# Normalising steps moved from VectorE to ScalarE and GpSimd, top-two operands moved to PSUM, and a longer ring for the scan of a macaron layer

**Profiler page.** One profiled execution on the slowest core, in us unless ns is written; L12 is line 12 of the kernel. 1 busy time (PEld: TensorE's weight loads), 2 busy tenths in 40 slices (PEclk: granted clock), 3 DMA queues, 4 the chain that ended last, 5 costly groups with the idle time before them and its releaser, 6 DMA issues. The chain is left out here.

```text
span 1020.1 us, 8185 instructions
## 1 busy us (share of the span) xinstructions
PE 761.7 (75%) x2296; PEld 316.3 (31%) x2296; DVE 747.1 (73%) x1343; ACT 472.0 (46%) x860; POOL 425.9 (42%) x348
## 2 busy tenths in 40 slices
PE   1665487769778867987798977887789679766837
PEld 0231233224333333333333432343333233232312
DVE  1430488769868887888878995898678887898632
ACT  1225353535365544645465637553565346433312
POOL 0000542574336533564257433753365335755300
PEclk9986597759799988999789978997899879957958
DMA  4201400140023200440035003320233002302002
GB/s 130 93 1 52 123 1 0 52 124 1 1 104 115 52 1 12 136 122 1 0 115 155 1 1 115 104 51 1 73 97 91 1 0 84 93 1 83 12 17 76
DMA packets 32957, 58.37 MB, mean 57 GB/s; under 512 B 6064, under 2 KB 15504, under 8 KB 32912
## 3 DMA queue, kind: packets, MB, share of 16 engines
q1 hardware_dynamic: 31760, 56.15, 19.0%
q10 hardware_dynamic: 1152, 1.70, 0.5%
HBM read 38.70 MB, written 2.36 MB: 40 GB/s over the span
## 5 line engine op out<-in xcount | busy, mean ns | idle before, releaser
L1021 POOL TENSOR_TENSOR pS<-hS,Crep 128x512 f32<-128x512 f32 x256 | 326.7, 1279 | 411.8 <-DVE hS L778 411.2
L778 DVE TENSOR_TENSOR_SCAN hS<-pA,bS 128x512 f32<-128x512 f32 x256 | 310.6, 1214 | 60.5 <-ACT pA L581 60.4
L414 PE MATMUL pA<-stk,rep_sel 128*128 128x512 f32 x256 | 160.9, 629 | 115.2 <-DVE hS L778 115.0
L581 ACT ACTIVATE pA<-pA,a_neg 128x512 f32<-128x512 f32 x256 | 166.5, 651 | 67.1 <-PE pA L414 66.5
L770 DVE TENSOR_TENSOR bS<-pU,Brep 128x512 f32<-128x512 f32 x256 | 173.5, 678 | 31.3 <-PE pU L423 30.8
L618 ACT ACTIVATE hid<-tS 128x512 f32<-128x512 f32 x144 | 90.6, 629 | 158.5 <-DVE tS L890 157.9
L395 PE MATMUL pAcc<-hid,w2T 128*128 128x512 f32 x288 | 153.5, 615 | 11.0 <-ACT hid L618 10.8
L414 PEld LDWEIGHTS pA<-stk,rep_sel 128*128 128x128 f32 x256 | 54.0, 211 | 239.2 <-DVE hS L778 197.6
L423 PE MATMUL pU<-stk,rep_sel 128*128 128x512 f32 x256 | 113.5, 444 | 12.4 <-DMA stk<-lo 12.4
L431 PE MATMUL pY<-pS,sum_sel 128*32 128x512 f32 x512 | 79.5, 697 | 14.0 <-POOL pS L1021 14.0
L389 PE MATMUL bank_w<-xnT_w,w1T 128*128 128x512 f32 x144 | 82.0, 653 | 9.0 <-DVE tS L890 8.3
(11 more groups left out here) (141 smaller groups left out, 825.9 us busy)
## 6 DMA issues: line engine op xcount, KB each, us to landing
wbc<-w_dram SPq DMA_DIRECT2D x64, 512.0 KB, 4.9
stk<-lo SPq DMA_DIRECT2D x64, 128.0 KB, 2.3
stk<-hi_dt SPq DMA_DIRECT2D x32, 128.0 KB, 2.3
stk<-hi_du SPq DMA_DIRECT2D x32, 128.0 KB, 2.3
x_in<-in_x SPq DMA_DIRECT2D x8, 256.0 KB, 6.9
out<-x SPq DMA_DIRECT2D x8, 256.0 KB, 2.6
hS<-in_rep_sel ACTq DMA_DIRECT2D x2, 256.0 KB, 7.3
w1T<-in_w1T ACTq DMA_DIRECT2D x2, 256.0 KB, 8.8
```

Of the source, the lines that this page charges most:

```text
L414: pe.matmul(pA[k % 2][:], rep_sel[:, s, :], stk[0][h][:, q, :], start=True, stop=True).then_inc(dtrep_ok, 1)
L581: act.activation(pA[k % 2][:], pA[k % 2][:], ACT.Exp, scale=a_neg[:, k:k + 1]).then_inc(dA_ok, 1)
L778: dve.tensor_tensor_scan(hS[k % 4][:], pA[k % 2][:], bS[k % 4][:], 0.0, ALU.mult, ALU.add).then_inc(h_ok, 1)
L1021: pool.tensor_tensor(pS[k % 8][:], hS[k % 4][:], Crep[p][:], ALU.mult).then_inc(p_ok, 1)
```

**Starting point.**

| | before |
|---|---|
| time, median of 3 runs | 1019.83 us (1018.96 to 1023.27) |
| profiled execution | 1022.07 us, span 1020.1 us, mean TensorE clock 0.866 |
| TensorE busy | 761.7 us (75%) |
| VectorE busy | 747.1 us (73%) |
| ScalarE busy | 472.0 us (46%) |
| GpSimd busy | 425.9 us (42%) |

**Computes.**

```python
def ffn(x):                       # E = 8 experts, top 2, D = H = 128
    logits = einsum('btd,ed->bte', x, gate_w)
    _, idx = top_k(logits + lb_bias, 2)
    w = sigmoid(take_along_axis(logits, idx)); w = w / (w.sum(-1) + 1e-6)
    hidden = square(relu(einsum('nd,ehd->neh', xf, w1)))
    moe = einsum('ned,ne->nd', einsum('neh,edh->ned', hidden, w2), onehot(idx) @ w)
    return moe + square(relu(x @ cfc.T)) @ cproj.T

def attn(x):                      # d_inner 256, 16 states, 4 taps
    out = rmsnorm(x, norm_w)
    x_branch, z = split(out @ in_proj_w.T)
    u = silu(causal_conv(x_branch, conv_w) + conv_b)
    dt_low, B, C = split(u @ x_proj_w.T)
    dt = softplus(dt_low @ dt_proj_w.T + dt_proj_b)
    h[t] = exp(dt[t] * A) * h[t-1] + dt[t] * u[t] * B[t];  y[t] = sum_n h[t] * C[t] + D * u[t]
    return rmsnorm((y * silu(z)) @ out_proj_w.T + x, norm_f_w)

x = x + 0.5 * ffn(layernorm(x))
x = x + attn(layernorm(x))
x = x + 0.5 * ffn(layernorm(x))
```

**Modification.** Three groups of edits. (1) The scan's ring: the dt product has one PSUM bank instead of two, ScalarE writes its exponential to one of four SBUF tiles (aS) instead of in place, TensorE replicates dt three steps ahead and ScalarE works two steps ahead; dt*u has three banks instead of two, and the product with B is written in place there instead of to SBUF. (2) The tiles first, ranked, we, gates, part of best and the sum of the top-two, and the residual sum rr, lie in free columns of the PSUM bank bank_w. (3) The normalised w input (xn_w) and the convolution's input (xm) are made by ScalarE from a bias and a scale; ln, which is needed only for the residual, is made by GpSimd. Step numbers of the side work are shifted with this.

```diff
         gap_ = {c: sb(f"gap_{c}", [P, TT]) for c in ("w", "x", "y")}
         lnv = {c: sb(f"lnv_{c}", [P, TT]) for c in ("w", "x", "y")}
-        nb_x = sb("nb_x", [P, TT])
...
-        first = sb("first", [P, GR, E])
         second = sb("second", [P, GR, E])
         mask = sb("mask", [P, GR, E])
         sig = sb("sig", [P, GR, E])
-        we = sb("we", [P, GR, E])
         sw = sb("sw", [P, TT, 2 * E])
-        best = [sb(f"best{i}", [P, GR]) for i in range(4)]
+        best_s = [sb(f"best{i}", [P, GR]) for i in range(2)]
         wsum = sb("wsum", [P, GR])
...
         stk = [[sb(f"stk{i}{h}", [P, 2, L], F32R) for h in range(HV)] for i in range(2)]
-        bS = [sb(f"bS{i}", [P, L]) for i in range(4)]
+        aS = [sb(f"aS{i}", [P, L]) for i in range(4)]
...
 
...
-        pU = [ps(f"pU{i}") for i in range(2)]
+        pA = ps("pA")
+        pU = [ps(f"pU{i}") for i in range(3)]
         pY = ps("pY")
         bank = {"w": ps("bank_w"), "x": ps("bank_x")}
         pAcc = ps("pAcc")
+
+        def top_tile(i):
+            return bank["w"][:, 64 + 64 * i:128 + 64 * i].rearrange("p (a e) -> p a e", e=E)
+
+        first, ranked, we, gates = (top_tile(i) for i in range(4))
+        best = [bank["w"][:, 384:384 + GR], best_s[0], bank["w"][:, 384 + GR:384 + 2 * GR], best_s[1]]
+        wsum_p = bank["w"][:, 384 + 2 * GR:384 + 3 * GR]
 
...
-        X_FIN, X_STACK = 11, 2
-        X_E = (1, 2, 4, 5, 6, 7, 8, 9, 10)
-        X_D = (2, 4, 5, 6, 7, 8, 9, 10, 11)
-
-        Y_LN, Y_NORM, Y_XM, Y_T = 11, 12, 13, 14
-        Y_TAP = ((15, 15, 15, 15), (16, 16, 16, 16))
-        Y_Z, Y_SILU, Y_XP = (15, 16), 16, 19
+        X_FIN, X_STACK = 10, 2
+        X_E = (0, 1, 2, 3, 4, 5, 6, 7, 8)
+        X_D = (1, 2, 3, 4, 5, 6, 7, 8, 9)
+
+        Y_LN, Y_NORM, Y_XM, Y_T, Y_RES = 10, 11, 12, 13, 14
+        Y_TAP = ((14, 14, 14, 14), (15, 15, 15, 16))
+        Y_Z, Y_SILU, Y_XP = (14, 15), 17, 19
...
-        W_ST, W_NORM, W_T, W_SWT, W_FIN = 8, 8, 9, 19, 1
+        W_ST, W_NORM, W_XN, W_T, W_SWT, W_FIN = 8, 9, 10, 11, 18, 1
...
-        GATE, TOP, TOP_SQRT, TOP_END = 10, 15, 17, 18
+        GATE, W_BIAS, TOP, TOP_SQRT, TOP_END = 12, 13, 14, 17, 17
...
         Y0_SLOT, SUM_LAG = 19, 5
+        A_PE, A_ACT = 3, 2
...
 
             def replicate_dt(n, k):
                 h, s, q = selected(k)
+                if k % (RG * CG) == 0:
+                    pe.wait_ge(stk_ok[h], n * 128 + 128)
                 g = n * NT + k
-                if later(g - 1):
-                    pe.wait_ge(h_ok, g - 1)
-                pe.matmul(pA[k % 2][:], rep_sel[:, s, :], stk[0][h][:, q, :], start=True, stop=True).then_inc(dtrep_ok, 1)
+                if later(g):
+                    pe.wait_ge(dA_ok, g)
+                pe.matmul(pA[:], rep_sel[:, s, :], stk[0][h][:, q, :], start=True, stop=True).then_inc(dtrep_ok, 1)
 
             def replicate_dtu(n, k):
                 h, s, q = selected(k)
                 if k % (RG * CG) == 0:
                     pe.wait_ge(stk_ok[h], n * 128 + 128)
                 g = n * NT + k
-                if later(g - 1):
-                    pe.wait_ge(b_ok, g - 1)
-                pe.matmul(pU[k % 2][:], rep_sel[:, s, :], stk[1][h][:, q, :], start=True, stop=True).then_inc(durep_ok, 1)
+                if later(g - 2):
+                    pe.wait_ge(h_ok, g - 2)
+                pe.matmul(pU[g % 3][:], rep_sel[:, s, :], stk[1][h][:, q, :], start=True, stop=True).then_inc(durep_ok, 1)
...
                 if "g" in parts and k == G_T:
                     pe.wait_ge(xn_ok["x"], mg + 1)
                     if "w" in parts:
-                        pe.wait_ge(rr_ok, mw + 1)
...
                         pe.wait_ge(ex_ok["x"], mg + 1)
                         pe.wait_ge(biased_ok["x"], mg + 1)
                     else:
...
                 for k in range(NT):
                     if k == 0 and n == 0:
                         replicate_dtu(n, 0)
+                        replicate_dt(n, 0)
                         replicate_dtu(n, 1)
-                        replicate_dt(n, 0)
-                    if k + 1 < NT:
-                        replicate_dt(n, k + 1)
-                    elif more(n):
-                        replicate_dt(n + 1, 0)
+                        replicate_dt(n, 1)
+                        replicate_dt(n, 2)
                     if k + 2 < NT:
                         replicate_dtu(n, k + 2)
                     elif more(n):
@@ -558,6 +564,10 @@
                     if k >= SUM_LAG and (k - SUM_LAG) % CG == 0:
                         state_sum(n, (k - SUM_LAG) // CG)
                     side_slot(k, n, p, parts)
+                    if k + A_PE < NT:
+                        replicate_dt(n, k + A_PE)
+                    elif more(n):
+                        replicate_dt(n + 1, k + A_PE - NT)
...
                 act.activation(dst, tmp, ACT.Exp, scale=-0.5).then_inc(ok, 1)
 
             def dA(n, k):
-                act.wait_ge(dtrep_ok, n * NT + k + 1)
-                act.activation(pA[k % 2][:], pA[k % 2][:], ACT.Exp, scale=a_neg[:, k:k + 1]).then_inc(dA_ok, 1)
+                g = n * NT + k
+                act.wait_ge(dtrep_ok, g + 1)
+                if later(g - 3):
+                    act.wait_ge(h_ok, g - 3)
+                act.activation(aS[k % 4][:], pA[:], ACT.Exp, scale=a_neg[:, k:k + 1]).then_inc(dA_ok, 1)
 
             def layer_rstd(c, m):
                 act.wait_ge(stats_ok[c], m + 1)
                 inv_sqrt(var_[c][:], lnv[c][:], rstd[c][:], lnv_ok[c], m, rstd_ok[c])
+
+            def scaled(dst, src, bias, scale, ok, m):
+                act.wait_ge(ok, m + 1)
+                for a in range(TT):
+                    last = act.activation(dst[:, a, :], src[:, a, :], ACT.Identity, bias=bias[:, a:a + 1], scale=scale[:, a:a + 1])
+                return last
 
...
-                            act.activation(nrm[:, a, :], rr[:, a, :], ACT.Square,
+                            act.activation(nrm[:, a, :], bank["w"][:, a * P:(a + 1) * P], ACT.Square,
...
+                    if k == W_XN:
+                        scaled(xn["w"], x2, nb["w"], rstd["w"], nb_ok["w"], mw).then_inc(xn_ok["w"], 1)
...
                     if k == G_NORM:
-                        act.wait_ge(nb_ok, mg + 1)
-                        for a in range(TT):
-                            last = act.activation(xn["x"][:, a, :], x_in[p][:, a, :], ACT.Identity, bias=nb_x[:, a:a + 1],
-                                                  scale=rstd["x"][:, a:a + 1])
-                        last.then_inc(xn_ok["x"], 1)
+                        scaled(xn["x"], x_in[p], nb["x"], rstd["x"], nb_ok["x"], mg).then_inc(xn_ok["x"], 1)
...
-                if "w" in parts and k == TOP:
+                if "w" in parts and k == W_BIAS:
                     gate_exp("w", use_w(mw, U_GATE), mw)
...
+                    if k == Y_XM:
+                        scaled(xm, x1[1 - p], nb["y"], s_y, nb_ok["y"], m).then_inc(xm_ok, 1)
...
                 for k in range(NT):
                     if k == 0 and n == 0:
                         dA(n, 0)
-                    if k + 1 < NT:
-                        dA(n, k + 1)
+                        dA(n, 1)
+                    if k + A_ACT < NT:
+                        dA(n, k + A_ACT)
                     elif more(n):
-                        dA(n + 1, 0)
+                        dA(n + 1, k + A_ACT - NT)
...
-                dve.tensor_tensor(bS[k % 4][:], pU[k % 2][:], Brep[p][:], ALU.mult).then_inc(b_ok, 1)
+                dve.tensor_tensor(pU[g % 3][:], pU[g % 3][:], Brep[p][:], ALU.mult).then_inc(b_ok, 1)
...
-                dve.tensor_tensor_scan(hS[k % 4][:], pA[k % 2][:], bS[k % 4][:], 0.0, ALU.mult, ALU.add).then_inc(h_ok, 1)
+                dve.tensor_tensor_scan(hS[k % 4][:], aS[k % 4][:], pU[g % 3][:], 0.0, ALU.mult, ALU.add).then_inc(h_ok, 1)
...
-                dve.tensor_scalar(mean[:], mean[:], -0.5 if c == "x" else 0.5, None, ALU.mult).then_inc(agg_ok[c], 1)
+                dve.tensor_scalar(mean[:], mean[:], -0.5, None, ALU.mult).then_inc(agg_ok[c], 1)
...
-            def normalise(c, src, dst, m, ok):
-                dve.wait_ge(rstd_ok[c], m + 1)
-                dve.wait_ge(stats_ok[c], m + 1)
-                for a in range(TT):
-                    last = dve.tensor_scalar(dst[:, a, :], src[:, a, :], mean_[c][:, a:a + 1], rstd[c][:, a:a + 1],
-                                             ALU.subtract, ALU.mult)
-                last.then_inc(ok, 1)
-
...
                 if part == 0:
                     if "g" in parts:
                         dve.wait_ge(biased_ok["x"], n + 3)
+                        dve.wait_ge(ex_ok["x"], n + 3)
                     if "w" in parts:
                         dve.wait_ge(biased_ok["w"], n)
+                        dve.wait_ge(ex_ok["w"], n)
                     dve.tensor_reduce(best[0][:, gs], bi, AX, ALU.max).then_inc(topk, 1)
                     dve.wait_ge(topk, done + 1)
...
```

(61 more changed lines are left out.)

**Effect.** Run time went down by 5.4%.

The changed kernel took 965.5 us (median of 4 runs, 962.3 to 966.8) against 1019.6 us for the kernel before; the ratio is 0.946, with a 95% interval of 0.942 to 0.949. That is 54 us less.

A forecast was written before the change was run, and what follows sets the result against it. The prediction took VectorE to bound the middle of each batch and TensorE's expert matmuls to be the closer limit outside it. Its sum was 1020 - 45 (VectorE) - 15 (ring) + 3 (start and end) = 963 us, range 935 to 1000.

The forecast's parts named there:

- VectorE bounds the middle of each sequence: Between 488 and 494 us VectorE, at layer normalisations and top-two, is busy 5.83 of 6 us and sets the limit.
- VectorE loses 67 us of work, 45 of them on the path: Normalising steps moved off VectorE save some 35 us, cheaper top-two steps about 32 us; 45 us of this shortens the run.
- Small steps are dear because VectorE waits for GpSimd at the SBUF, and a PSUM operand avoids it: In the top-two, same-sized small steps cost 0.21 or 0.8 to 1.0 us; PSUM operands save about 32 us of VectorE work.
- the dear ones: Top-two steps: three of 10.8, 10.7 and 8.9 us falling to 2.3 us each; with mask and reciprocal about 32 us saved.
- The two new products: Two tiny products per batch that come back to VectorE when the normalising steps leave it, about 3 us.
- The ring gives 15 us back: With dt matmuls three steps ahead, 15 us of the scans' 60.5 us of idle time for dA comes back.
- 3 us more for the serial start and end: Longer chains in the serial start and end, from work moved to ScalarE and GpSimd, cost 3 us.
- The strongest way to a slower time: TensorE stalls behind the longer-held dtu bank and single dt bank, 64 us, giving 1039 us; chance of slower 0.10.

**Why the prediction was right in its number and wrong in its sum.**

The forecast was 963 us, in a range of 935 to 1000, against 965.5 us measured. The sum behind it, 45 us from VectorE's lighter load and 15 us from the longer ring, against 3 us lost to longer chains at the start and end, is not what happened. The runs make it up as follows, each with the parts not named as in the kernel before:

| | time | difference |
|---|---|---|
| kernel before | 1020 us | |
| new step numbers, and the residual sum in PSUM | 963.2 us | -57 us |
| and the normalising steps off VectorE, the top-two's tiles in PSUM | 943.4 us | -20 us |
| and the new ring, the whole change | 965.5 us | +22 us |

**The main cause** of the 54 us is the new place of the convolution and Silu in the fixed order. Before, ScalarE came to Silu while TensorE was still at the convolution's taps, started it late, and held the next exponential behind 4.5 us of Silu and its two table loads. In the sequence that was read, the scan of step 18 waited 3.97 us, all but ScalarE stood still, and TensorE's granted clock then was 0.55 and 0.60 for 8 us; the first product after the scan of step 20 waited another 2.51 us for it. With the taps up to one step earlier and Silu one step later, the step after the scan of step 17 fell from 7.44 to 1.84 us and that of step 20 from 4.23 to 1.71 us. Putting only these numbers back, in the kernel with nothing but step numbers and residual sum changed, took it from 963.2 to 1016.1 us. That run shows the price of the place and not each link of the chain: there VectorE met the late Silu at the mask, not at the scan of step 18. They were not put back in the whole changed kernel.

**The steps of the forecast, one by one:**

- *VectorE bounds the middle of each sequence.* It was true of the stretch that was read, 5.83 of 6 us busy, and that hid the costliest stretch, which begins 10 us behind it and has VectorE busy for 0.46 of 4 us.
- *The shifted step numbers.* They were no term of the sum at all. This is the step that failed most: with the residual sum, which was not measured apart from them, it left out 57 us, and 53 of these went again when the convolution's and Silu's numbers were put back.
- *VectorE loses 67 us of work, 45 of them on the path.* It lost 57 us in the changed kernel. Beside the old ring, 53 us less work (747.8 to 694.9 us busy) paid 20 us. Beside the new ring, putting the normalising steps back took the kernel from 965.5 to 971.5 us for 25 us of work, and the top-two's tiles back in SBUF to 978.4 us for 28 us. More than half of the work was not on the path; VectorE stood idle for 270 us of the changed kernel.
- *Small steps are dear because VectorE waits for GpSimd at the SBUF, and a PSUM operand avoids it.* The runs bear this out: with the tiles alone moved back to SBUF one such step took 0.98 us, in PSUM 0.21 us. The reciprocal, which the forecast counted among the dear ones, did not get cheaper (437 ns each before, 445 ns after). What was also missed is that the wait hits the next in line. Two products of four columns, both inputs in SBUF, now stand where GpSimd, let go by a scan, has just begun its product (in one sequence GpSimd at 454.87 us and nb_y at 454.88 us), and take 1.14 us each. The two new products (s_y and nb_y) were reckoned at 3 us and took 10.3 us, and an old one (q_y), which the forecast did not name, rose from 1.3 to 9.1 us. By the Trainium skill's page "SBUF — State Buffer", section "🔬 SBUF: two separate sides", VectorE and GpSimd share a port pair that one instruction holds whole; VectorE needs it for an instruction with two SBUF inputs, against a GpSimd instruction that reads SBUF, or in one of its 2-port modes. The trace agrees for these products and for the scan (1.21 us with one input in PSUM, 1.54 us in the mean with both in SBUF). One of the dear steps, at 0.97 us, has a single input tensor in SBUF; whether it ran in such a mode no run here shows.
- *The ring gives 15 us back, for much of the scans' 60.5 us of waiting is TensorE being late with other work.* Half of it, 29.7 us, was ScalarE at Silu. The ring cost 22 us, and 9 us when put into the kernel before alone. The scans' waiting did vanish, but the products' waits for TensorE grew from 31 to 62 us and those of the w experts' steps for it from 26 to 53 us. The changed kernel's trace shows how: a single dt bank makes TensorE, which takes its work in order, stand where ScalarE is late, 3.6 us at Silu, and its clock then fell to 0.50. In a variant of the ring, with two dt*u banks and the product in SBUF, a second dt bank took the time from 1032.4 to 975.0 us. How much of the 22 us is the single dt bank, and how much the longer hold of a dt*u bank or the place of the dt matmuls in TensorE's order, was not measured apart.
- *3 us more for the serial start and end.* The time ahead of the first scan and behind the start of the last fell from 178.2 to 175.9 us.
- *The strongest way to a slower time* named just this stall, at 64 us. The ring as a whole cost 22 us, and it met a gain that the forecast did not have.

So the number was right by luck. The errors are -57 us left out, +37 us for a ring with the wrong sign, +25 us too much gain from VectorE's work and -3 us for a loss at the ends that did not come; together they make 2 us. A right total was no proof of its parts.

**What to carry to other kernels.**

In a fixed order over several engines, look for the stretch where all engines but one stand still before counting the work of the busiest one. A long instruction with table loads belongs where its inputs are already there and nothing due soon is queued behind it. A buffer between two in-order engines that is reduced to one ties the first to the delays of the second: here three steps ahead through one bank was slower than one step ahead through two. When one change has several parts, undo them jointly and not only one at a time. One at a time, two parts here showed 19 us and the ring less than nothing, and the step numbers, which with the residual sum gave 57 us, were in none of the three.

**What the runs showed of the hardware that was not expected.**

- A scan of 512 columns takes 1210 ns with one input in PSUM (1196 to 1221 ns) and 1536 ns in the mean with both in SBUF beside GpSimd's products (from 1198 to 2280 ns in the run with the second dt bank, mean 1558 ns). Moving the product with B to PSUM or leaving the exponential there both avoid it.
- TensorE's idle time is paid twice: after 3.6 us of standing the granted clock of the next 4 us was 0.50, the lower of its two levels (1.2 of 2.4 GHz), and four matmuls of the x projection took 3.62 us there where they took 1.88 us at the full clock.
- Each Silu costs ScalarE 4.5 us: two table loads of 1283 ns and 1.91 us of work. The Trainium skill's page "ScalarE: Activation LUTs", section "What ACT_TABLE_LOAD costs", has the same 1283 ns and adds about 1380 ns of drain to each switch. Here the instruction ahead of the first load ends at 503.16 us, the load starts at 503.22 us and Silu at 504.52 us, 1.30 us behind it, so no such drain lies ahead of the load or behind it, and the measurement decides.
